# Products of ones ahead of the convolution, taps loaded by GpSimd's queue, nine residual tiles, and both additions ahead of the next input

## The chip, the cores and the metric

The kernel runs on the eight cores of one Trainium2 chip. Each core gets two of the sixteen images and works alone; nothing is exchanged. The time is the device time of the slowest core in microseconds, and the median of several runs is compared.

## What is computed

Per image, three depthwise convolutions (7x7, 5x5, 3x3) of the same input are added, a squeeze-and-excite gate is computed from the mean of every channel, and a 1x1 convolution over the gated channels is added to the input:

```
xm = dwconv7(x) + dwconv5(x) + dwconv3(x)          # with their biases
y  = sigmoid(relu(mean(xm) @ fc1_w.T + fc1_b) @ fc2_w.T + fc2_b)
out = einsum('nchw,oc->nohw', xm * y, w1x1) + b1x1 + x
```

x is 16 x 64 x 256 x 256 in float32. The gate needs the mean over the whole image, so the 1x1 convolution of an image can't begin before its depthwise convolution is finished.

## The kernel before

The three kernels are added into one of 7x7, and the depthwise convolution becomes products on TensorE. A table of weights for a pair of channels (whi and wlo, the upper and lower part of the float32 value) is made from a "box" that is read from HBM. The boxes come from `slides_scratch`, which the kernel writes itself at its start: GpSimd adds k5 and k3 into k7 (L337, L339), seven copies put the taps into `stage` (L346), and SP stores stage to HBM (L288) and loads boxes from it (L273, `load_box`). For the first two pairs a shortcut exists: `in_first` holds raw tables that VectorE adds (`first_box`, L452 and L454). The channels of an image are 32 pairs; x(p) is the input of pair p (544.5 KB, `load_x`, L260). VectorE splits x into hi and lo (`x_hi` L460, `x_lo` L466; for odd pairs of the second image GpSimd does the latter, L370). `conv(p)` is 36 products of 512 columns (L605): hi with whi, hi with wlo, lo with whi. ScalarE takes the result from PSUM to Y and sums it (`evacuate`, L405).

The work goes in steps t = 0 to 31 of two pairs each. Step t of the second image (t = 16 to 31) also makes output tile u = t - 16 of the first image: VectorE transposes a part of Y (`z_in`, L475), TensorE multiplies it with the gated 1x1 weights (`mix`, L626), VectorE adds the product, the bias and the residual tile of x (`add(u, 0)` and `add(u, 1)`, L483) in place, and GpSimd's queue stores the 1 MB tile (`store_out`, L243). Output tiles 16 to 31, of the second image, come after the last pair, in the tail; ScalarE's queue stores them. Residual tiles are loaded by SP (`load_res`, L282) into NR = 7 buffers: four of xres and, for the tail, three in the memory of xT, hi and lo. With seven buffers load u waits for the store of the tile that had its buffer before. On TensorE mix(u) stands after the even pair of its step (pair 2t), but mix(0) stands after pair 33, because the gate is computed meanwhile.

Each engine runs its own instructions in the order written, and SP issues its DMAs in order, so a load that waits for a semaphore holds all behind it. VectorE's order in a step is x_hi(2t+2), x_lo(2t+2), add(u,0), x_hi(2t+3), add(u,1), the transposes of tile u+1, x_lo(2t+3) (L539 to L556). SP's order is in L301 to L322. GpSimd begins with memsets of ones, whi, stage and wlo (L330 to L333) and then waits for the taps; they are loaded on SP's queue behind first_raw[0] (L252) and on ScalarE's behind x(0) (L418).

TensorE's `setup_products` (L568) come between pair 0 and pair 1.

Of the kernel before, what the change touches and what calls it, by code (L numbers as in the profile page):

```python
# [9 lines left out]
def conv_se_kernel(nc, blocks, resid, first, w7, b7, w5, b5, w3, b3, fc1_w, fc1_b, fc2_w, fc2_b, w1x1, b1x1, out):  # L10
    f32 = mybir.dt.float32
    f32r = mybir.dt.float32r
# [24 lines left out]
    BS = 6  # L37
# [10 lines left out]
    with ctx:  # L48
# [16 lines left out]
        boxes = sb("boxes", [P, BS, 2 * BOX])  # L65
        whi = sb("whi", [P, 2, 2 * TAB], f32r)
        wlo = sb("wlo", [P, 2, 2 * TAB], f32r)
# [82 lines left out]
        NR = 7  # L150
# [29 lines left out]
        RES = [xres[:, k] for k in range(4)] + [late[:, Z * k:Z * k + Z] for k in (0, 1, 3)]  # L180
# [3 lines left out]
        for u_ in range(N * STEPS):  # L184
            late_order = (0, 1, 2, 4, 3, 5, 6)
            b_ = u_ % 4 if u_ < TAIL else late_order[(u_ - TAIL) % NR]
            loads[b_] += 1

            res_buf.append((b_, loads[b_], stores[b_] or pooled[b_], stores[b_] == 0))
            if u_ < TAIL:  # L190
                pooled[b_] += 1
            else:
                stores[b_] += 2 if u_ >= N * STEPS - 2 else 1
# [55 lines left out]
        def _(sp):  # L249
            sp.dma_start(first_raw[0], first[0]).then_inc(first_loaded[0], 16)  # L250
            for dst, src in ((k7, w7[:, 0]), (k5, w5[:, 0])):
                sp.dma_start(dst, src).then_inc(kern_loaded, 16)  # L252
# [48 lines left out]
            for t in range(N * STEPS):  # L301
                u = t - STEPS
                load_box(2 * t + 5)
                load_x(2 * t + 4)
                load_box(2 * t + 6)
                load_x(2 * t + 5)
                if t == N * STEPS - 1:

                    sp.wait_ge(conv_done, 2 * NP - 6)
                    load_res(TAIL + 3)  # L310
                if u >= 0:
                    load_res(u + 3)
                if t in (STEPS // 4, STEPS // 2, 3 * STEPS // 4):
                    load_res(t * 4 // STEPS - 1)

            load_res(TAIL + 4)

            sp.wait_ge(conv_done, 2 * NP - 2)
            load_res(TAIL + 5)
            sp.wait_ge(conv_done, 2 * NP)  # L320
            for u in range(TAIL, N * STEPS):
                load_res(u + 6)  # L322
# [6 lines left out]
        def _(pool):  # L329
            nc.gpsimd.memset(ones[:, :], 1.0).then_inc(consts_made, 1)  # L330
            nc.gpsimd.memset(whi[:, :, :].bitcast(f32).rearrange("p a e -> p (a e)"), 0.0).then_inc(tabs_zeroed, 1)
            nc.gpsimd.memset(stage, 0.0).then_inc(stage_zeroed, 1)
# [52 lines left out]
        def _(act):  # L385
# [32 lines left out]
            act.dma_start(k3, w3[:, 0]).then_inc(kern_loaded, 16)  # L418
# [28 lines left out]
        def _(dve):  # L447
# [91 lines left out]
            for t in range(N * STEPS):  # L539
                u = t - STEPS  # L540
                if 2 * t + 2 < NP:
                    x_hi(2 * t + 2)
                    x_lo(2 * t + 2)
                if u >= 0:
                    add(u, 0)
                if 2 * t + 3 < NP:
                    x_hi(2 * t + 3)
                if u >= 0:
                    add(u, 1)
                if (t + 1) % STEPS and u >= 0:  # L550
                    z_in(u + 1, 0)
                    z_in(u + 1, 1)
                if 2 * t + 3 < NP:
                    x_lo(2 * t + 3)
                if (t + 1) % STEPS == 0:
                    gate_head((t + 1) // STEPS)  # L556
# [9 lines left out]
        def _(pe):  # L566
# [63 lines left out]
            def sum_parts(n):  # L630
                pe.wait_ge(se_step, 5 * n - 3)

                need(pe, out_done, 2 * STEPS * (n - 1))
                mm(ps_se[:, 0:R], ones[:, :], part[:, :], start=True, stop=True).then_inc(se_sum, 1)

# [93 lines left out]
```

## Time and profile before

| | us |
|---|---|
| median of 3 runs | 441.5 (441.1 to 443.34) |
| the profiled execution | 441.08 |
| its span, slowest core | 439.3 |
| spans of the eight cores | 434.7 to 439.3 |
| TensorE products busy | 392.7 (89%) |
| VectorE busy | 274.3 (62%) |
| ScalarE busy | 120.0 (27%) |
| GpSimd busy | 111.9 (25%) |
| HBM read and written | 78.32 and 34.31 MB, 256 GB/s over the span |

Busy times are those of the core that ended last. The page divides the span into 40 slices, lists groups of instructions by their line in the kernel and follows the chain of waits back from the last instruction. PE is TensorE's products, PEld its weight loads, DVE VectorE, ACT ScalarE, POOL GpSimd, SP the SyncE; a name with q at its end is the queue of that engine. A high busy share of TensorE does not say that it runs at its full pace.

### The profile page before, as it was taken

To read this page: it belongs to the slowest core of one execution; us is meant where nothing else is said; L and a number is where in the kernel's file an instruction comes from. 1 tells how busy PE (TensorE), PEld (TensorE's weight loads), DVE (VectorE), ACT (ScalarE), POOL (GpSimd) and SP (SyncE) were. 2 spreads that over 40 slices of the span, in tenths; PEclk is the share of its full clock that TensorE was granted. 3 is DMA by queue.
4 is the path that set the end of the run, shared out by engine and by line. 5 is a ranking of instruction groups with operands and counts; after the bars stand their busy time and mean duration, and the time that the engine had idled before them with its cause. 6 is when DMAs were issued, how large, how long until landed. Compare 5 with 4: busy or idle time off the path is not lost.

```text
span 439.3 us, 8081 instructions; the slowest of 8 cores (434.7 to 439.3 us)
## 1 busy us (share of the span) xinstructions
PE 392.7 (89%) x3344; PEld 256.9 (58%) x3344; DVE 274.3 (62%) x267; ACT 120.0 (27%) x327; POOL 111.9 (25%) x121
## 2 busy tenths in 40 slices
PE   1999999999999999999999999999998669887840
PEld 1778887887778876666666666666665212222200
DVE  3547444353534427996478675776653899997661
ACT  1134344343434343333333333333332000000000
POOL 5322212121121231444434434343333000000000
PEclk9999999999999999999999999999999696675565
DMA  6688565456447546889998999989978899999997
GB/s 177 144 221 253 179 223 182 136 209 203 138 141 263 184 127 225 275 251 283 306 316 284 301 295 319 326 301 310 296 279 263 288 346 280 333 330 317 317 397 287
DMA packets 38153, 113.17 MB, mean 258 GB/s; under 512 B 5092, under 2 KB 21092, under 8 KB 30180
## 3 DMA queue, kind: packets, MB, share of 16 engines
q1 hardware_dynamic: 32148, 78.38, 59.6%
q10 hardware_dynamic: 3664, 17.49, 11.0%
q0 software_dynamic: 2304, 16.78, 9.6%
q8 instruction: 26, 0.43, 0.4%
q14 instruction: 11, 0.09, 0.1%
HBM read 78.32 MB, written 34.31 MB: 256 GB/s over the span
## 4 chain that ended last, share of the span: by engine, by line
PE 78%; DMA 10%; DVE 6%; issue 1%; POOL 1%; DVEq 1%; ACT 0%; SPq 0%; POOLq 0%; ACTq 0%
PE ps_conv L605 67%; PE ps_mix L626 10%; DMA out_tiles<-xres 5%; DMA xres<-in_residual 4%; DVE zT L475 2%; DMA Y<-in_L_conv_w 2%; DVE late L475 2%; DVE xres L483 1%; DVE late L483 1%; PE ps_conv L626 1%; DVEq L48 1%; ACT Y L405 0%; POOL xres L346 0%; POOL Y L337 0%; POOL wlo L365 0%
## 5 line engine op out<-in xcount | busy, mean ns | idle before, releaser
L405 ACT ACTIVATE Y<-ps_conv,cbias 128x512 f32<-128x512 f32 x128 | 91.8, 733 | 208.5 <-PE ps_conv L605 193.5
L605 PE MATMUL ps_conv<-hi,whi 64*128 64x512 f32 (+1 forms) x768 | 117.9, 419 | 9.1 <-DVE hi L460 9.1
L460 DVE CAST hi<-xT 128x1089 fp32r<-128x1089 f32 x64 | 53.2, 831 | 105.6 <-PE ps_conv L605 63.1
L605 PE MATMUL ps_conv<-hi,wlo 64*128 64x512 f32 (+1 forms) x768 | 116.0, 414 | 0.9 <-POOL wlo L365 0.9
L605 PE MATMUL ps_conv<-lo,whi 64*128 64x512 f32 (+1 forms) x768 | 116.2, 415 | 0.0
L605 PEld LDWEIGHTS ps_conv<-hi,whi 64*128 64x128 f32 (+1 forms) x768 | 80.0, 189 | 41.0 <-ACT Y L405 13.0
L365 POOL TENSOR_TENSOR wlo<-boxes,whi 128x256 fp32r<-128x256 f32 x64 | 56.3, 880 | 163.4 <-ACT whi L394 163.2
L605 PEld LDWEIGHTS ps_conv<-hi,wlo 64*128 64x128 f32 (+1 forms) x768 | 81.4, 190 | 22.4 <-POOL wlo L365 1.6
L605 PEld LDWEIGHTS ps_conv<-lo,whi 64*128 64x128 f32 (+1 forms) x768 | 81.3, 189 | 21.2
L626 PE MATMUL ps_mix<-zT,w 32*64 32x512 f32 x768 | 64.8, 695 | 10.8 <-DVE zT L475 8.2
L466 DVE TENSOR_TENSOR lo<-xT,hi 128x1089 fp32r<-128x1089 f32 x48 | 64.8, 1350 | 1.7
L483 DVE SCALAR_TENSOR_TENSOR xres<-ps_mix,ob,xres 128x1024 f32<-128x1024 f32 x42 | 53.1, 1275 | 16.0 <-PE ps_mix L626 14.6
L475 DVE STREAM_TRANSPOSE zT<-Y 128x1024 f32<-128x1024 f32 x48 | 56.9, 1220 | 0.0
L626 PEld LDWEIGHTS ps_mix<-zT,w 32*64 32x64 f32 x768 | 19.4, 145 | 46.6 <-issue 37.6
L626 PE MATMUL ps_conv<-late,w 32*64 32x512 f32 x256 | 31.7, 849 | 8.4 <-DVE late L475 8.4
L370 POOL TENSOR_TENSOR lo<-xT,hi 128x1089 fp32r<-128x1089 f32 x16 | 37.5, 2342 | 0.0
L394 ACT ACTIVATE whi<-boxes 128x256 fp32r<-128x256 f32 x64 | 26.6, 416 | 8.4 <-DVE boxes L454 7.6
L626 PEld LDWEIGHTS ps_conv<-late,w 32*64 32x64 f32 x256 | 9.0, 170 | 31.1 <-issue 25.1
L405 ACT ACTIVATION_READ_ACCUMULATOR Y<-ps_conv,cbias 128x1 f32 x128 | 24.6, 192 | 0.0
L243 POOL DMA_DIRECT2D out_tiles<-xres x16 | 9.4, 585 | 58.0 <-DVE xres L483 54.4
L475 DVE STREAM_TRANSPOSE late<-Y 128x1024 f32<-128x1024 f32 x16 | 18.9, 1218 | 0.0
L483 DVE SCALAR_TENSOR_TENSOR xres<-ps_conv,ob,xres 128x1024 f32<-128x1024 f32 x10 | 12.3, 1271 | 4.1 <-DMA xres<-in_residual 4.1
(46 smaller groups left out, 41.6 us busy)
## 6 DMA issues: line engine op xcount, KB each, us to landing
xT<-in_blocks SPq DMA_DIRECT2D x63, 544.5 KB, 6.5
xres<-in_residual SPq DMA_DIRECT2D x26, 1024.0 KB, 12.2
out_tiles<-xres POOLq DMA_DIRECT2D x16, 1024.0 KB, 11.0
out_tiles<-xres ACTq DMA_DIRECT2D x8, 1024.0 KB, 19.0
boxes<-slides_scratch SPq DMA_DIRECT2D x124, 64.0 KB, 5.5
late<-in_residual SPq DMA_DIRECT2D x6, 1024.0 KB, 17.0
out_tiles<-late ACTq DMA_DIRECT2D x6, 1024.0 KB, 18.5
out_tiles<-xres ACTq DMA_DIRECT2D x4, 512.0 KB, 9.9
```

The costliest lines, as they stand in the source:

```text
L48: with ctx:
L243: eng.dma_start(out[u // STEPS, u % STEPS, :, part_ * k:part_ * k + part_], RES[b][:, part_ * k:part_ * k + part_]).then_inc((out_pooled i ...
L365: nc.gpsimd.tensor_tensor(inner(wlo, p), box_of(p), inner(whi, p).bitcast(f32), ALU.subtract).then_inc(wlo_done, 1)
L370: nc.gpsimd.tensor_tensor(lo[:, slot(p)], patch(p), hi[:, p % HS].bitcast(f32), ALU.subtract).then_inc(lo_pool, 1)
L394: nc.scalar.activation(inner(whi, p), box_of(p), ACT.Copy).then_inc(whi_done, 1)
L405: nc.scalar.activation(kept(n, c + a, h), ps_conv[:, (2 * p + a) % 4].rearrange("p (j m k) -> p m k j", j=JB, k=2), ACT.Identity, bias=cbi ...
L460: nc.vector.tensor_copy(hi[:, p % HS], patch(p)).then_inc(hi_done, 1)
L466: nc.vector.tensor_tensor(lo[:, slot(p)], patch(p), hi[:, p % HS].bitcast(f32), ALU.subtract).then_inc(lo_vec, 1)
L475: nc.vector.transpose(z_part(u, h), emptied(u, h)).then_inc(tz_done, 1)
L483: nc.vector.scalar_tensor_tensor(out=part_, in0=banks[:, 2 * b:2 * b + 2].rearrange("p t e -> p (t e)"), scalar=ob1[:, 0:1], in1=part_, op ...
L605: last = mm(ps_conv[:, (2 * p + a) % 4], taps, window, start=(k == 0 and rb == 0 and s == 0), stop=(k == 2 and rb == 1 and s == 2))
L626: last = mm(banks[C * j:C * j + C, q], w2[rows, h], z_part(u, h)[rows, NB * j:NB * j + NB], start=(h == 0), stop=(h == 1))
```

## The change

Five things are done. (1) TensorE gets six products of ones with ones, 512 columns each and in float32, ahead of pair 0; nothing reads their result. (2) The three loads of the taps move from SP's and ScalarE's queues to GpSimd's, between its memset of ones and its other memsets, of which stage's is now first. (3) BS goes from 6 to 8 boxes, and boxes, whi and wlo are put into one piece of memory, late2, of exactly two residual tiles. (4) NR goes from 7 to 9: the two new buffers are tile 7 (in the place of the boxes) and tile 8 (in the place of whi and wlo); the order of buffers in the tail is new, and SP's waits with it: load 19 waits for the last w_lo, load 20 for pair 62, loads 21 to 23 for pair 63. (5) On VectorE add(u,0) and add(u,1) come first in a step, ahead of x_hi and x_lo of the next pairs.

```diff
-    BS = 6
+    BS = 8
...
-        NR = 7
+        NR = 9
...
+        RES = ([xres[:, k] for k in range(4)] + [late[:, Z * k:Z * k + Z] for k in (0, 1, 3)]
+               + [late2[:, Z * k:Z * k + Z] for k in range(2)])
+        assert BS * 2 * BOX == Z and 8 * TAB == Z
...
-            late_order = (0, 1, 2, 4, 3, 5, 6)
+            late_order = (0, 1, 4, 7, 5, 6, 2, 8, 3)
...
             sp.dma_start(first_raw[0], first[0]).then_inc(first_loaded[0], 16)
-            for dst, src in ((k7, w7[:, 0]), (k5, w5[:, 0])):
-                sp.dma_start(dst, src).then_inc(kern_loaded, 16)
             sp.dma_start(first_raw[1], first[1]).then_inc(first_loaded[1], 16)
...
                 if t == N * STEPS - 1:
 
                     sp.wait_ge(conv_done, 2 * NP - 6)
-                    load_res(TAIL + 3)
                 if u >= 0:
                     load_res(u + 3)
                 if t in (STEPS // 4, STEPS // 2, 3 * STEPS // 4):
                     load_res(t * 4 // STEPS - 1)
 
+
+            sp.wait_ge(wlo_done, NP)
+            load_res(TAIL + 3)
+            sp.wait_ge(conv_done, 2 * NP - 2)
             load_res(TAIL + 4)
-
-            sp.wait_ge(conv_done, 2 * NP - 2)
-            load_res(TAIL + 5)
             sp.wait_ge(conv_done, 2 * NP)
+            for u in range(TAIL + 5, TAIL + 8):
+                load_res(u)
             for u in range(TAIL, N * STEPS):
-                load_res(u + 6)
+                load_res(u + 8)
...
             nc.gpsimd.memset(ones[:, :], 1.0).then_inc(consts_made, 1)
+            for dst, src in ((k7, w7[:, 0]), (k5, w5[:, 0]), (k3, w3[:, 0])):
+                pool.dma_start(dst, src).then_inc(kern_loaded, 16)
+            nc.gpsimd.memset(stage, 0.0).then_inc(stage_zeroed, 1)
             nc.gpsimd.memset(whi[:, :, :].bitcast(f32).rearrange("p a e -> p (a e)"), 0.0).then_inc(tabs_zeroed, 1)
-            nc.gpsimd.memset(stage, 0.0).then_inc(stage_zeroed, 1)
...
-            act.dma_start(k3, w3[:, 0]).then_inc(kern_loaded, 16)
...
                 u = t - STEPS
+
+                if u >= 0:
+                    add(u, 0)
+                    add(u, 1)
                 if 2 * t + 2 < NP:
                     x_hi(2 * t + 2)
                     x_lo(2 * t + 2)
-                if u >= 0:
-                    add(u, 0)
                 if 2 * t + 3 < NP:
                     x_hi(2 * t + 3)
-                if u >= 0:
-                    add(u, 1)
...
+            pe.wait_ge(consts_made, 1)
+            for _ in range(6):
+                mm(ps_mix[:, 3], ones[:, :], bass.AP(ones, 0, [[P, P], [0, 4], [1, P]]), start=True, stop=True)
```

## Rows read from the trace of the kernel before

**Rows 1.** The head of the page.

```profile
span 439.3 us, 8081 instructions; the slowest of 8 cores (434.7 to 439.3 us)
```

**Rows 2.** The list of cores: span in us, mean granted clock.

```profile
core 4: 439.3 us, clock 0.929
core 5: 435.2 us, clock 0.933
...
core 7: 439.2 us, clock 0.930
```

**Rows 3.** The chain that ended last, core 4: start us, us, what.

```profile
1.81 7.13 DMA Y<-in_L_conv_w
...
12.91 5.49 PE ps_conv L605 x24
...
334.24 4.77 PE ps_conv L605 x36
...
387.98 23.05 DMA out_tiles<-xres
```

**Rows 4.** Timeline of the start, core 4: start us, us, engine, line.

```profile
4.28 0.94 POOL L333 MEMSET wlo<- 128x1024 f32 x1
...
9.06 2.93 PE L605 MATMUL ps_conv<-hi,whi 64*128 64x512 f32 x12 [9.06 <-DVE hi L460]
...
22.72 0.42 ACT L394 ACTIVATE whi<-boxes 128x256 fp32r<-128x256 f32 x1 [0.76 <-DMA boxes<-slides_scratch]
...
23.64 0.19 PEld L605 LDWEIGHTS ps_conv<-hi,whi 64*128 64x128 f32 x1
```

**Rows 5.** DMA issues: what, engine, count, KB each, median us to landing.

```profile
Y<-in_L_conv_fc_w ACTq DMA_DIRECT2D x1, 1.0 KB, 2.8
```

**Rows 6.** The chain of core 7, last pair of the convolution.

```profile
337.63 4.77 PE ps_conv L605 x36
```

**Rows 7.** Timeline around the first mix, core 4.

```profile
166.25 0.72 DVE L460 CAST hi<-xT 128x1089 fp32r<-128x1089 f32 x1
...
168.90 2.00 PE L626 MATMUL ps_mix<-zT,w 32*64 32x512 f32 x32
...
171.00 1.28 DVE L483 SCALAR_TENSOR_TENSOR xres<-ps_mix,ob,xres 128x1024 f32<-128x1024 f32 x1 [2.70 <-PE ps_mix L626]
...
174.03 2.36 DVE L475 STREAM_TRANSPOSE zT<-Y 128x1024 f32<-128x1024 f32 x2
...
176.31 2.27 DVE L460 CAST hi<-xT 128x1089 fp32r<-128x1089 f32 x1
```

**Rows 8.** Windows after the convolution, of core 1, then of core 2.

```profile
339.00:339.50 0.50, 0.28 (x2) 0.28 (x2) 0.50 (x2) 0.00 (x0) 0.00 (x0) 0.72 1.16 246
...
346.50:347.00 0.50, 0.00 (x0) 0.00 (x0) 0.50 (x1) 0.13 (x1) 0.00 (x0) 0.56 0.39 164
```

**Rows 9.** Timeline of the end and the tail, core 4.

```profile
328.53 0.33 SPq L282 DMA_DIRECT2D xres<-in_residual  x1
...
329.13 0.58 POOL L243 DMA_DIRECT2D out_tiles<-xres  x1 [5.23 <-DVE xres L483]
...
342.76 2.90 SPq L282 DMA_DIRECT2D xres<-in_residual  x2
...
353.06 2.43 DVE L483 SCALAR_TENSOR_TENSOR xres<-ps_conv,ob,xres 128x1024 f32<-128x1024 f32 x2
```

**Rows 10.** Windows of core 4; the last three columns: clock, DMA share, GB/s.

```profile
320.00:326.60 6.60, 6.60 (x70) 4.02 (x68) 2.97 (x3) 1.81 (x5) 2.62 (x2) 1.00 0.94 370
326.60:331.40 4.80, 4.80 (x40) 3.62 (x39) 4.51 (x5) 1.80 (x5) 2.17 (x3) 1.00 0.11 43
...
344.00:346.00 2.00, 1.45 (x16) 0.67 (x24) 2.00 (x5) 0.00 (x0) 0.00 (x0) 0.50 0.52 70
...
350.00:437.00 87.00, 57.89 (x465) 15.03 (x448) 68.94 (x59) 0.00 (x0) 0.00 (x0) 0.69 1.00 334
```

**Rows 11.** Windows of core 5, the same columns.

```profile
326.60:331.40 4.80, 4.80 (x54) 3.12 (x58) 3.03 (x3) 2.11 (x7) 3.73 (x3) 1.00 0.62 169
```

More of the change, by code:

```diff
@@ L64, in conv_se_kernel @@
         lo = nc.alloc_sbuf_tensor_at("lo", [P, XS, XN], f32r, offset=room)
-        boxes = sb("boxes", [P, BS, 2 * BOX])
-        whi = sb("whi", [P, 2, 2 * TAB], f32r)
-        wlo = sb("wlo", [P, 2, 2 * TAB], f32r)
+        room2 = -(-nc.sbuf_base // 32) * 32
+        late2 = sb("late2", [P, BS * 2 * BOX + 8 * TAB])
+        boxes = nc.alloc_sbuf_tensor_at("boxes", [P, BS, 2 * BOX], f32, offset=room2)
+        whi = nc.alloc_sbuf_tensor_at("whi", [P, 2, 2 * TAB], f32r, offset=room2 + 4 * BS * 2 * BOX)
+        wlo = nc.alloc_sbuf_tensor_at("wlo", [P, 2, 2 * TAB], f32r, offset=room2 + 4 * BS * 2 * BOX + 16 * TAB)
         xres = sb("xres", [P, 4, Z])
@@ L177, in lo_of @@
             return (lo_pool, by_pool) if p in pool_pairs else (lo_vec, p + 1 - by_pool)
-        RES = [xres[:, k] for k in range(4)] + [late[:, Z * k:Z * k + Z] for k in (0, 1, 3)]
+        RES = ([xres[:, k] for k in range(4)] + [late[:, Z * k:Z * k + Z] for k in (0, 1, 3)]
+               + [late2[:, Z * k:Z * k + Z] for k in range(2)])
+        assert BS * 2 * BOX == Z and 8 * TAB == Z
         TAIL = LAST * STEPS
```

## Prediction, before the changed kernel ran

> **What bounds the kernel now.** I read the page's head first [rows 1]. The span of the profiled execution is 439.3 us, and its own time is 441.08 us, so 1.8 us lie around the span; the median of the three runs shown is 441.5, 0.4 above the profiled one. The list of cores comes next [rows 2]: core 4 ends last at 439.3, its neighbour core 5 ends at 435.2, and core 7 at 439.2.
>
> The chain of waits then splits the time [rows 3]. At the start it goes over the kernels of the convolution that arrive by DMA (7.13 us until 8.94), over GpSimd's preparation, and reaches TensorE at 12.91. From there to the end of the convolution at 339.01 (334.24 + 4.77) TensorE never waits, apart from less than 1 us. After it the chain is one of stores, loads and additions: one store of an output tile alone stands in it with 23.05 us. So there are three stretches: a start bound by a chain of small steps, a middle bound by TensorE, a tail of 100 us bound by transfers. In the tail the DMA engines are busy 1.00 of the time from 350 to 437 at 334 GB/s [rows 10]; only before 350 are there holes.
>
> A caution from the cores: core 7 ends its convolution at 342.40, 3.4 us after core 4 [rows 6], and still ends its span 0.1 us earlier [rows 2]. A few us of TensorE time on one core are not carried one to one to the end.
>
> **Start: taps by GpSimd's queue and the products of ones.** Before, k7 and k5 are issued on SP's queue behind the first raw table, k3 on ScalarE's behind x(0). Both of these are hundreds of KB. They land at 8.94. A small load with nothing large ahead of it on its queue, the 1 KB of fc weights, lands in 2.8 us [rows 5]. GpSimd now issues three DMAs right after the memset of ones. One issue takes 0.58 us on its timeline for a whole tile [rows 9]; three are 1.7 us, and the last leaves at about 2.7. Landing lies between 2.7 + 2.8 = 5.5 and 2.7 + 7.1 = 9.8. The issues are paid by GpSimd itself: its three memsets, which ended at 5.22 (4.28 + 0.94) [rows 4], end at 7.0. I take 7.1 for the start of the sum of kernels in place of 9.01. VectorE's work on the first tables is then beside it and may stretch it by some 0.4, so the steps behind (kernels, stage, w_lo(0), stores of slides, loads of boxes) move up by 1.5 us; the bounds are +2.0 and -0.8. SP is rid of two issues, so first_raw[1] and x(1) leave 1.2 earlier; what they take of the bandwidth from x(0) is small, since all three are queued before 3.5 anyway: nothing, at most 0.3.
>
> The Trainium skill speaks against this part: the page Trainium Kernel Development and Optimization (Key Constraints) says that DMAs from the three issuing engines run on the same 16 engines and interleave, and that issuing from several engines saves only the sequencer's time. By that rule the taps would land no earlier than 8.9 and this part would give nothing; 7.1 us against 2.8 us for small loads speaks for waiting in the queue itself.
>
> The products of ones: six calls, each of 512 columns in f32, which the trace would show as twelve instructions (mix has 16 calls and shows 32). The nearest row is mix: 32 such instructions in 2.00 us [rows 7], on tiles of 32 x 64, eight of which fill the array; four instructions per tile in 1.93 are 0.48 us each. A product over the whole array has no neighbour beside it, so twelve cost 5.8 us at the full pace and 11.6 us at half. They start at 1.1 and end between 6.9 and 12.7. TensorE's first real products start at 9.06 now [rows 4]. Their pace is the point: the 24 after 12.91 take 5.49 us, 0.229 each, the last 36 of the convolution take 4.77, 0.132 each [rows 3]. The pace changes at 19.5 on core 4, after 6.6 us of nearly unbroken products, and only at 26 on core 7. With the same delay counted from 1.1, the products of ones turn fast by 7.7 with 56% done and end at 10.2; x(0)'s first twelve run to 11.7, about when w_lo(0) comes (12.87 - 1.5 = 11.4).
>
> What is late next: the boxes of pair 2. They go over stage, slides in HBM and back, and w_hi(2) waits for them and ends at 23.14, while TensorE loads its first weights of pair 2 at 23.64 [rows 4]. So the faster pace of pairs 0 and 1 (3 to 4 us) gains only these 0.5 us, and the 1.5 us of the taps move the boxes too: 23.89 becomes about 21.9, **2.0 us** earlier on core 4. On cores that stay at the slow pace until 26, as 7, it is about 5. If taps bring nothing, 0.5; if all goes well, 2.5.
>
> **Middle: the additions ahead of the input.** In a usual step mix(u) ends, then come add(u,0), add(u,1) (2.43 together, as in the tail [rows 9]) and x_hi(2t+2) (0.72 [rows 7]): 3.3 us with the waits, while TensorE has the 4.6 us of pair 2t+1 ahead. Cost zero, with 1.3 us of cover; the two transposes (2.36 [rows 7]) end 7.7 us after mix(u), and mix(u+1) wants them at 9.2. What is queued behind the waiting add(u,0) on VectorE is the input of the next pairs, and TensorE waits for it if the addition is late by over 1.3 us. Stores of image 0 leave 1 to 3 us earlier, because no cast stands between the two additions.
>
> One step is different: step 16. mix(0) is put after pair 33 (in all others mix comes after the even pair), and the next thing on TensorE is pair 34, whose x_hi is in the same step of VectorE. Before, x_hi(34) was done at 166.97 and mix(0) at 170.90 [rows 7]. After, it stands behind both additions, which begin at 171.0: 171.0 + 2.4 + 0.7 = 174.1. TensorE stands still for 3.2 us. mix(1) waited 0.9 for its transposes; that wait goes. Net **+2.4 us**. The granted clock can fall in the pause: after the end of the convolution it falls 2.5 us later on core 1 and 4.8 on core 2 [rows 8], within 3.2 us on four of the eight cores, and returns after 4 to 5 us of products. A fall costs half of such a stretch, 2.2 us. With half of the cores hit I add **+1.1**; the bounds of this term are 0 and 2.2.
>
> **Tail: nine residual tiles.** Before, load 17 leaves at 328.53, store 14 at 329.13, and then load 18 waits for store 14 to land: 342.76 [rows 9]. Everything behind it on SP, loads 20, 21 and 22, waits too, until 345.2 to 346.7. The windows show it: from 326.6 to 331.4 the DMA engines are busy 0.11, from 344 to 346 they are busy 0.52 [rows 10]. That is 4.3 + 1.0 = 5.2 us of engine time unused just ahead of a stretch that is busy 1.00. After: store 14 leaves at 325.8, as its additions no longer wait for x(62); load 18 goes to late[0] at once; load 19 goes to the place of the boxes when w_lo(63) is done (330.5), load 20 after pair 62 (332.3), loads 21, 22 and 23 at the end of pair 63. Over 10 tiles are on their way between 326 and 350, where 8 were, so both holes fill but for 1.2 us (a transfer's first bytes come some 2 us after its issue). Gain **-4.0 us**. The bounds: -2, if core 5, whose own holes lie 2 us aside [rows 11], only gives back what it had while core 4 stood still; -6.5, if the loads that move ahead of the first store also run at the 370 GB/s seen from 320 to 326.6 [rows 10]: 22.2 us at 370 are 8.2 MB where 6.0 were moved, and 2.2 MB at 334 are 6.5 us. Enough work: VectorE alone needs 4.8 us a tile (2.43 + 2.36), 72 us for the last 15 tiles after 351, so it would be done at 423; it is not the bound.
>
> The page HBM Reference of the Trainium skill (Specifications, TRN2) gives the two cores of a domain about 358 GB/s each. By it core 4 could move 8.0 MB between 327.8 and 350 where it moved 6.0, and the tail would gain 6 us at most; core 4 exceeded that figure for 6 us, at 370 GB/s from 320 to 326.6 [rows 10].
>
> **The sum.** -2.0 + 2.4 + 1.1 - 4.0 = -2.5 us, on 441.08 gives 438.6, and with the 0.4 of the median **439.0**.
>
> **Rivals.** (a) *The tail's holes are not worth their time*: both cores of a pair compete, and what core 4 fills core 5 loses. For it: core 5 ran at 169 GB/s in core 4's hole, against it: 169 is half of the 334 that a busy core moves [rows 10, 11]. Tail -1.5: 441.5. (b) *The start gives nothing*, because the queue is not what delays the taps, or the products of ones hold TensorE until 12.7: start 0 to -0.5, so 440.7. This is also the case in which the ones do not do what they are for. (c) *Slower*: the additions hold back the input in every step. The place is add(u,0) ahead of x_hi(2t+2) in steps 17 to 30; it decides from 1.3 us of lateness on (a residual that lands late, or operations of VectorE stretched beside GpSimd's: one cast took 2.27 instead of 0.72 [rows 7]). With 0.5 us a step over 14 steps it is +7: 439.0 + 7 = 446. Against it: no addition in the convolution waits for its residual, and GpSimd's subtraction falls after 7.4 us of the step, when VectorE is nearly through. (d) *More in the tail*: -2.5 + 2.4 - 6.5 = -6.6, with no fall of the clock, gives 434.9.
>
> **Chances.** The forecast 0.42, in a range of its own of 437.3 to 440.8; (a) 0.15, (b) 0.12, (c) 0.11, (d) 0.14 (434 to 437.3); 0.06 for what I don't see. The range that reaches to (a) and (b) and half of (d) is 435.3 to 443.0. A difference of 0.5% (2.2 us) is about what a measurement of this kernel can tell from no change. Faster than 439.3 means most of the forecast (0.30), (d) and a little of the others: 0.50; within 0.5%: 0.36; slower: 0.14.
>
> **What would show it.** The kernels' sum on GpSimd at about 7, first weights of pair 2 at about 22, conv products at 0.13 each from pair 0 on. A gap of 3 us on TensorE ahead of pair 34, none elsewhere. No window below 0.5 of DMA share between 329 and 430. What would make it wrong: taps landing after 9, gaps in steps 17 to 30, or an end of the convolution near 340 with the holes filled and the end of the span unmoved.

## The result, and the profile after

Over twenty runs of each kernel, one after the other on the same chip, the changed kernel has a median of 443.34 us and the kernel before 441.08. The ratio is 1.0043, interval 1.0025 to 1.006: a little slower, where I forecast 439.0 in 435.3 to 443.0. Ratios and mean spans, here and below, are taken from fast runs alone, without slow ones such as two of the kernel before (457.68 and 459.27 us), so a ratio is not quite the quotient of the medians. The profiled execution took 444.14 us, and its last core is again core 4.

The list of cores of the changed kernel (span in us, mean granted clock) answers to [rows 2]:

```profile
core 2: 432.9 us, clock 0.943
core 3: 435.4 us, clock 0.933
core 4: 442.3 us, clock 0.926
core 5: 438.6 us, clock 0.926
```

The cores now lie 9.4 us apart, where they were 4.6 apart. The slowest moved by +3.0; the mean of the eight, 437.0 before, is 437.6. I split each core's span at the start of mix(0) and at the end of the convolution, both of which stand in its chain of waits. Means of the eight cores (core 4 in brackets), from one profile of each kernel:

| | until mix(0) | mix(0) to end of convolution | tail |
|---|---|---|---|
| before | 168.6 (169.0) | 170.05 (170.05) | 98.4 (100.3) |
| after | 169.0 (169.3) | 174.9 (179.6) | 93.7 (93.4) |
| forecast | -2.0 | +3.5 | -4.0 |
| found | +0.4 (+0.3) | +4.9 (+9.6) | -4.7 (-6.9) |

"Found" is after less before. The middle before is 170.05 on every core; that makes it a good ruler.

**The start.** The timeline of core 4 after the change answers to [rows 4]; columns are start, duration, engine and line, and in brackets the idle time before and its releaser:

```profile
1.01 7.10 PE L646 MATMUL ps_mix<-ones 128*128 128x512 f32 x12 [1.01 <-POOL ones L336]
1.33 1.70 POOL L338 DMA_DIRECT2D Y<-in_L_conv_w  x3 [0.37 <-issue]
...
6.40 0.97 POOL L341 MEMSET wlo<- 128x1024 f32 x1
...
9.43 1.76 PE L612 MATMUL ps_conv<-hi,whi 64*128 64x512 f32 x12 [1.31 <-DVE hi L467]
9.64 1.05 POOL L345 TENSOR_TENSOR Y<-Y 64x25 f32<-64x25 f32 x1 [2.27 <-DMA Y<-in_L_conv_w]
...
13.27 0.80 PE L612 MATMUL ps_conv<-hi,wlo 64*128 64x512 f32 x2 [2.08 <-POOL wlo L373]
...
23.60 0.42 ACT L402 ACTIVATE whi<-boxes 128x256 fp32r<-128x256 f32 x1 [1.59 <-DMA boxes<-slides_scratch]
24.08 1.33 PEld L612 LDWEIGHTS ps_conv<-hi,whi 64*128 64x128 f32 x12 [0.18 <-issue]
```

The three issues cost what I took (1.70 us), and the memsets end at 7.4. But the kernels' sum still waits 2.27 us for the taps and begins at 9.64, not at 7.1. The issues of the changed kernel, with the median us to landing in the last column, say where that goes; before, the same three took 5.9, 7.1 and 6.3:

```profile
Y<-in_L_conv_w POOLq DMA_DIRECT2D x1, 12.2 KB, 6.6
Y<-in_L_conv_w POOLq DMA_DIRECT2D x1, 6.2 KB, 6.8
Y<-in_L_conv_w POOLq DMA_DIRECT2D x1, 2.2 KB, 7.1
```

The products of ones work at first: the twelve real ones after them take 1.76 us where they took 2.93. Then TensorE waits 2.08 us for w_lo(0), and in the windows of core 4 (clock, DMA share and GB/s last) the granted clock is at its lower level, 1.2 GHz, for most of the 5 us that follow:

```profile
9.40:11.20 1.80, 1.76 (x12) 1.20 (x12) 1.77 (x3) 0.00 (x0) 1.41 (x3) 1.00 0.22 54
...
13.20:18.50 5.30, 5.23 (x26) 4.16 (x27) 2.83 (x5) 0.00 (x0) 2.35 (x10) 0.54 0.66 149
...
171.30:174.50 3.20, 0.00 (x0) 0.00 (x0) 3.17 (x4) 0.00 (x0) 0.45 (x1) 1.00 0.77 233
174.50:177.50 3.00, 2.97 (x16) 2.70 (x18) 3.00 (x3) 0.00 (x0) 1.10 (x3) 0.60 0.84 344
177.50:180.50 3.00, 3.00 (x22) 2.40 (x20) 1.98 (x2) 0.00 (x0) 1.90 (x1) 0.83 0.04 16
```

Pair 2 begins at 24.08, 0.4 us later than before. **The pause of step 16** is in the last three windows: no product from 171.3 to 174.5, then a granted clock of 0.60 and 0.83. The timeline of core 4 there:

```profile
169.18 2.00 PE L633 MATMUL ps_mix<-zT,w 32*64 32x512 f32 x32
...
171.28 2.47 DVE L490 SCALAR_TENSOR_TENSOR xres<-ps_mix,ob,xres 128x1024 f32<-128x1024 f32 x2 [4.70 <-PE ps_mix L633]
173.67 0.72 DVE L467 CAST hi<-xT 128x1089 fp32r<-128x1089 f32 x1
...
174.53 2.52 PE L612 MATMUL ps_conv<-hi,whi 64*128 64x512 f32 x12 [3.35 <-DVE hi L467]
```

Both additions, one cast, 3.35 us of waiting: as drawn. **What was not drawn** stands 150 us further on. The chain of waits of core 4 (start, us, what):

```profile
180.70 1.93 PE ps_mix L633 x32
182.63 9.20 PE ps_conv L612 x72
...
285.67 12.02 DMA out_tiles<-xres
...
303.46 21.47 DMA xT<-in_blocks
...
324.95 0.73 DVE hi L467
...
326.98 4.17 PE ps_mix L633 x32
331.15 11.03 PE ps_conv L612 x72
342.18 1.93 PE ps_mix L633 x32
344.11 4.77 PE ps_conv L612 x36
```

A step is 1.93 + 9.20 = 11.13 us, one like the next, until the input of a pair comes late: it is 21.47 us on its way. Then mix takes 4.17 instead of 1.93 and the 72 products 11.03 instead of 9.20; the step before is 1.6 us too long. Core 4 loses 5.7 us in this way and core 5 1.8.

Core 6 also has a longer middle, 1.2 us above the usual, but no late input. Its chain has the excess in pair 34, right behind the pause, where core 4 took 6.17 us for the same products; the granted clock of core 6 stayed low for longer (0.50 until 180.0, then 0.74 until 182.5):

```profile
175.13 7.33 PE ps_conv L612 x36
```

VectorE had waited for x in the kernel before too: sixteen times by over 0.3 us on core 4 between mix(0) and the end of the convolution, the longest here. None of these waits reached TensorE.

```profile
323.59 0.89 DVE L460 CAST hi<-xT 128x1089 fp32r<-128x1089 f32 x1 [4.54 <-DMA xT<-in_blocks]
```

**The tail** is what I hoped for. Windows of core 4 after, for [rows 10]:

```profile
326.60:331.40 4.80, 4.42 (x34) 1.21 (x36) 2.78 (x4) 1.79 (x5) 2.38 (x2) 0.72 1.03 302
331.40:350.00 18.60, 17.43 (x140) 12.19 (x138) 8.56 (x8) 4.37 (x12) 4.34 (x4) 0.89 0.98 321
350.00:437.00 87.00, 59.42 (x514) 17.10 (x514) 75.85 (x71) 0.88 (x4) 0.00 (x0) 0.75 1.00 333
```

The hole with a DMA share of 0.11 is full, and the later one is gone: the share is 0.98 from 331.4 to 350.

### The profile page after: what moved, and what is told of

It reads as the page before. It is cut to its first block, busy times and chain, and to the rows that moved or that the text cites. A ratio compares the mean times of both kernels' runs of the same rounds, so it can differ in the third digit from the quotient of the medians.

```text
span 442.3 us, 8106 instructions; the slowest of 8 cores (432.9 to 442.3 us)
## 1 busy us (share of the span) xinstructions
PE 399.0 (90%) x3356; PEld 274.1 (62%) x3356; DVE 264.6 (60%) x267; ACT 119.6 (27%) x327; POOL 107.7 (24%) x124
## 4 chain that ended last, share of the span: by engine, by line
PE 70%; DVE 12%; DMA 9%; issue 3%; SPq 1%; POOL 1%; DVEq 0%; ACT 0%; POOLq 0%; ACTq 0%
PE ps_conv L612 59%; PE ps_mix L633 9%; DMA xT<-in_blocks 5%; DVE zT L482 3%; DMA out_tiles<-xres 3%; DVE late L482 3%; DVE xres L490 3%; DVE late L490 2%; PE ps_conv L633 2%; DMA Y<-in_L_conv_w 2%; SPq L277 1%; ACT Y L413 0%; POOL xres L354 0%; DVE hi L467 0%; DVEq L48 0%
## 5 line engine op out<-in xcount | busy, mean ns | idle before, releaser
L612 PE MATMUL ps_conv<-hi,whi 64*128 64x512 f32 (+1 forms) x768 | 111.8, 421 | 4.7 <-DVE hi L467 4.7
L612 PE MATMUL ps_conv<-hi,wlo 64*128 64x512 f32 (+1 forms) x768 | 110.4, 418 | 2.1 <-POOL wlo L373 2.1
L612 PE MATMUL ps_conv<-lo,whi 64*128 64x512 f32 (+1 forms) x768 | 109.0, 414 | 0.0
L612 PEld LDWEIGHTS ps_conv<-hi,whi 64*128 64x128 f32 (+1 forms) x768 | 79.3, 190 | 34.3 <-ACT Y L413 11.4
L373 POOL TENSOR_TENSOR wlo<-boxes,whi 128x256 fp32r<-128x256 f32 x64 | 51.3, 801 | 193.1 <-ACT whi L402 193.1
L467 DVE CAST hi<-xT 128x1089 fp32r<-128x1089 f32 x64 | 46.4, 724 | 78.3 <-PE ps_conv L612 59.2
L490 DVE SCALAR_TENSOR_TENSOR xres<-ps_mix,ob,xres 128x1024 f32<-128x1024 f32 x40 | 49.5, 1276 | 59.9 <-PE ps_mix L633 59.9
L473 DVE TENSOR_TENSOR lo<-xT,hi 128x1089 fp32r<-128x1089 f32 x48 | 63.8, 1329 | 1.7
L633 PE MATMUL ps_conv<-late,w 32*64 32x512 f32 x256 | 29.6, 801 | 6.4 <-DVE late L482 6.3
L490 DVE SCALAR_TENSOR_TENSOR late<-ps_conv,ob,late 128x1024 f32<-128x1024 f32 x10 | 12.2, 1258 | 0.0
## 6 DMA issues: line engine op xcount, KB each, us to landing
out_tiles<-late ACTq DMA_DIRECT2D x2, 512.0 KB, 12.7
```

The costliest lines, as they stand in the source:

```text
L373: nc.gpsimd.tensor_tensor(inner(wlo, p), box_of(p), inner(whi, p).bitcast(f32), ALU.subtract).then_inc(wlo_done, 1)
L467: nc.vector.tensor_copy(hi[:, p % HS], patch(p)).then_inc(hi_done, 1)
L473: nc.vector.tensor_tensor(lo[:, slot(p)], patch(p), hi[:, p % HS].bitcast(f32), ALU.subtract).then_inc(lo_vec, 1)
L490: nc.vector.scalar_tensor_tensor(out=part_, in0=banks[:, 2 * b:2 * b + 2].rearrange("p t e -> p (t e)"), scalar=ob1[:, 0:1], in1=part_, op ...
L612: last = mm(ps_conv[:, (2 * p + a) % 4], taps, window, start=(k == 0 and rb == 0 and s == 0), stop=(k == 2 and rb == 1 and s == 2))
L633: last = mm(banks[C * j:C * j + C, q], w2[rows, h], z_part(u, h)[rows, NB * j:NB * j + NB], start=(h == 0), stop=(h == 1))
```

## Experiments

"Middle" is from mix(0) to the end of the convolution in what follows. The splits are means of the eight cores of one profiled execution, and ratios are to the kernel before on the same chip. The experiments ran on several chips, so ratios are compared here and not times. A single profile can be a lucky one: those of `add_only` (442.31 us), `add_but_first` (436.61) and `tiles_only` (437.92) are 2.5 to 2.7 us below the medians of their runs.

**The additions alone** (`add_only`, on the kernel before):

```
+                if u >= 0:
+                    add(u, 0)
+                    add(u, 1)
                 if 2 * t + 2 < NP:
                     x_hi(2 * t + 2)
                     x_lo(2 * t + 2)
-                if u >= 0:
-                    add(u, 0)
...
-                if u >= 0:
-                    add(u, 1)
```

> The kernel before with one edit: both additions of a step ahead of x_hi and x_lo of the next pairs. Theory A (the additions cost the convolution its unbroken run: a pause of 3.3 us ahead of pair 34 and a fall of the clock behind it): from the start of mix(0) to the end of the convolution 173 to 174 us on most cores where it was 170.05 on all eight, the tail as before (98 us in the mean), the time +3 to +5 us, 444 to 446. Theory B (the late inputs seen on two cores of the changed kernel come from the additions too): one or more cores show a second wait of TensorE for x_hi in the last five steps, and the time is above 446. Rival C (the additions are free beside the earlier stores, and the loss is made elsewhere): 170.05 stays, the time is within 1 us of before.

Measured: 444.8 us, ratio 1.0081 (1.0045 to 1.0116). The middle is 173.9 to 174.0 on seven cores and 175.1 on one, against 170.05: +3.9. The one core has its extra 1.1 us in pair 34 (7.30 us), as core 6 had after the change. No core has a late input in this profile, so theory B found no support. The loss is larger than that of the whole change; the tail, 97.1, is 1.3 us shorter than before.

**All but the step of mix(0)** (`add_but_first`: the changed kernel with the old order in step 16 alone):

```
-                if u >= 0:
+                if u > 0:
                     add(u, 0)
                     add(u, 1)
...
                     x_lo(2 * t + 2)
+                if u == 0:
+                    add(u, 0)
...
+                if u == 0:
+                    add(u, 1)
```

> The changed kernel with one edit: in step 16 VectorE keeps the old order, in the other fifteen the additions stay first. Theory A: no pause ahead of pair 34, no fall of the clock, from mix(0) to the end of the convolution 170.05 on cores without a late input; the tail stays at 93 to 95 us; the time falls by 4 us against the changed kernel, to 438 to 440, which is below the kernel before. Theory B: late inputs in the last steps stay on some cores, so the gain is only 1 to 3 us. Rival C: no difference to the changed kernel.

Measured: 439.19 us, ratio 0.9955 (0.9926 to 0.9985). The middle is 170.04: the cost of the new order sits in step 16 and in no other, which is rival (c) gone. No input was late in this profile, though the taps, the ones and the nine tiles are all in it.

**All but the additions** (`all_but_add`: the changed kernel with the old order in every step):

> The changed kernel with VectorE's old order in all steps. Theory A: the same as with the old order in step 16 alone, 438 to 440, from mix(0) to the end of the convolution 170.05. Theory B (the additions first in the fifteen other steps are what makes inputs late): this one is faster than the kernel with the old order in step 16 alone by 1 us or more, and no core waits for x_hi after pair 33. Rival D (late inputs come from nine tiles or the order of loads): late inputs here too.

Measured: 441.28 us, ratio 1.0007 (0.9971 to 1.0043); start 168.6, middle 170.2, tail 96.3. With the new order in steps 17 to 31 (`add_but_first`) the tail is 92.8. So there the additions are no neutral move: 3.5 us of tail come with it in these two profiles. Part of it can be seen in when store 14 leaves, 327.4 here and 326.3 there on core 4. Theory A, the same time as `add_but_first`, missed, though the two intervals overlap a little. Two cores have late inputs, by 0.3 and 0.6 us.

**The nine tiles alone** (`tiles_only`: BS = 8, late2, NR = 9 and SP's new waits, on the kernel before):

> The kernel before with nine residual tiles, eight boxes and SP's new waits, nothing else. Theory A: tail 93 to 95 us in the mean of the cores where it was 98.4, the middle 170.05, the start as before, the time 436.5 to 438. Rival D: inputs late on some cores, middle above 170.05 there, the time 439 to 441. Rival E (the tail's gain is bound to the later end of the convolution, as the late cores 2 and 7 of before had the shorter tail): tail above 96 us, the time 439 to 441.

Measured: 440.58 us, ratio 0.9988 (0.9963 to 1.0014); tail 95.2 against 98.4. The tiles alone shorten the tail by 3.2 us in the profile and the time by much less; theory A's 436.5 to 438 missed. One core has late inputs (1.6 us), with the old start and the old order.

**The pause without the fall of the clock** (`pause_filled`, on the changed kernel; the three products write PSUM that nothing reads):

```
                     mix(u)
+                    if u == 0:
+                        pe.wait_ge(evac_done, 2 * PAIRS + 2)
+                        for _ in range(3):
+                            mm(ps_conv[:, 0], ones[:, :], bass.AP(ones, 0, [[P, P], [0, 4], [1, P]]), start=True, stop=True)
```

> The changed kernel with three more products of ones (512 columns, float32, result unused) on TensorE between mix(0) and pair 34, where it stood still for 3.3 us. Theory A (the pause costs 3.3 us, less 0.9 for the wait of mix(1) that goes, and the fall of the clock behind it another 1.5 us): the clock does not fall, pair 34 takes 4.7 us as in the one core of the changed kernel whose clock stayed, and from mix(0) to the end of the convolution there are 172.4 to 172.9 us on all cores without a late input, where 173.95 was usual. Rival F (the 1.5 us of pair 34 are VectorE's, not the clock's): 173.9 stays. Time: 1 us less than the changed kernel.

The timeline of core 0 in this kernel shows the filling, and a real wait of only 0.58 us behind it:

```profile
172.06 2.00 PE L633 MATMUL ps_mix<-zT,w 32*64 32x512 f32 x32
173.99 2.84 PE L662 MATMUL ps_conv<-ones 128*128 128x512 f32 x6
176.55 0.72 DVE L467 CAST hi<-xT 128x1089 fp32r<-128x1089 f32 x1
177.41 0.98 PE L612 MATMUL ps_conv<-hi,whi 64*128 64x512 f32 x5 [0.58 <-DVE hi L467]
```

Measured: 442.2 us, ratio 1.0009 (0.9983 to 1.0036). The middle is 172.87 on six cores, where it is 173.97 after the change. So the pause is 172.87 - 170.05 = 2.8 us and the fall of the clock 1.1 on a core of the usual kind. The other two cores have late inputs, 5.0 and 1.2 us of them.

**The ones alone** (`ones_only`, on the kernel before: the six products ahead of pair 0):

> The kernel before with the six products of ones ahead of pair 0. Theory A (they bring pair 0's first twelve products to the full pace, but the wait for w_lo(0) lets the clock fall again on most cores, and where it doesn't the boxes of pair 2 are late): mix(0) starts at 167 to 170 on every core, none at 172 as cores 2 and 7 of before; the mean of mix(0) within 0.5 us of 168.0; the time within 1 us of before. Rival G (they save the 2 to 3 us of the slow pace): mean of mix(0) at 166 or less, time -2 us.

Measured: 441.95 us, ratio 1.0008 (0.999 to 1.0027). The two cores that began mix(0) at 172 now begin at 169.2 or before, the other six some 1 us later: the mean is 168.6, as before. The middle is over 170.05 on five cores, by 0.6 to 2.0, all of it late inputs in the last steps.

**The taps alone** (`taps_only`, on the kernel before: the three loads by GpSimd's queue and the new order of memsets):

> The kernel before with the taps on GpSimd's queue and stage's memset first. Theory A (small packets wait among the large transfers whatever queue they come from, so the taps land 7 us after their issue, and their issue is later than before): the sum of the kernels starts at 9.0 to 10.5 on the cores, where it was 7.1 to 9.4 before; mean of mix(0) later by 0.5 to 1.5 us; the time +0 to +1.5 us. Rival H (the changed kernel's late taps come from TensorE's products of ones or chance): the sum starts at 7 to 7.5.

Measured: 442.27 us, ratio 1.0023 (1.0007 to 1.0039). The kernels' sum begins at 9.6 to 10.8 us; before it was 6.7 to 9.4, mean 8.0. The part that I had at -1.5 us costs about 1. In the profile it is 0.6 at the start and 0.6 of late inputs, which five cores have.

**The two good parts** (`middle_and_tail`, on the kernel before: nine tiles, and the additions first in all steps but 16):

> The kernel before with nine residual tiles and with the additions first in all steps but 16; the start is that of before. Theory A (the new start costs 1 us): mean of mix(0) 168.0, 170.05 to the end of the convolution, tail 93 us, the time 437.5 to 438.5, 0.5 to 1 us below the changed kernel with the old order in step 16. Rival G (the new start is worth something): 440 or above.

Measured: **436.52 us, ratio 0.9903 (0.9871 to 0.9935)** in six runs, the fastest version here. Start 168.7, middle 170.04, tail 93.3. It differs from `add_but_first` only in having the old start. By the ratios it is 0.5% faster (some 2.3 us), measured on another chip, and the intervals (up to 0.9935, from 0.9926) just touch.

**With the ones again** (`ones_middle_tail`: `middle_and_tail` and the six products ahead of pair 0):

> Nine residual tiles, additions first in all steps but 16, the start of before and the six products of ones. Theory A: same time as without the ones, 436 to 438, with no core of which mix(0) starts at 171 or later. Rival G: 1 us or more faster than without them.

Measured: 440.07 us, ratio 0.9966 (0.9941 to 0.9991). The start is 1.0 us shorter (167.7), and yet by the ratios it is slower than without them, against theory A; one core loses 3.9 us in the middle to late inputs.

**Is it the queue or the traffic that delays the taps?** (`taps_alone`, on `taps_only`: the first large loads are held until the taps are in)

```
+            sp.wait_ge(kern_loaded, 3 * 16)
             sp.dma_start(first_raw[0], first[0]).then_inc(first_loaded[0], 16)
...
+            act.wait_ge(kern_loaded, 3 * 16)
             act.dma_start(patch(0), blocks[0, 0]).then_inc(x_loaded[0], 16)
```

> Measures the disputed landing by itself: taps on GpSimd's queue as in the change, and first_raw[0] (SP) and x(0) (ScalarE), with all behind them, issued only after the taps have landed. Theory A (the taps wait among the packets of the large transfers, whichever queue issued them): the taps land within 2 to 3 us of their last issue, at about 5 us, where they land at 9.6 to 11.2 in the changed kernel; everything after starts 4 us later, so the time is 3 to 5 us longer. Rival I (GpSimd's queue itself is slow with rows of under 200 bytes): they still land at 8 or later.

Its list of issues, the same three rows as above:

```profile
Y<-in_L_conv_w POOLq DMA_DIRECT2D x1, 12.2 KB, 2.0
Y<-in_L_conv_w POOLq DMA_DIRECT2D x1, 6.2 KB, 1.9
Y<-in_L_conv_w POOLq DMA_DIRECT2D x1, 2.2 KB, 1.9
```

The same queue, the same loads: 2.0 us in place of 6.6 to 7.1. The sum begins at 7.41 on every core, right behind the memsets. The delay is the traffic. (Its one time is 446.72 us; the large loads come later, and the first products with them, at 12.86 us on core 0. Six of its cores have late inputs, of up to 2.8 us.)

**Taps ahead of the large loads** (`taps_first`, on `middle_and_tail`, with the queues of before):

```
+            for dst, src in ((k7, w7[:, 0]), (k5, w5[:, 0])):
+                sp.dma_start(dst, src).then_inc(kern_loaded, 16)
             sp.dma_start(first_raw[0], first[0]).then_inc(first_loaded[0], 16)
-            for dst, src in ((k7, w7[:, 0]), (k5, w5[:, 0])):
-                sp.dma_start(dst, src).then_inc(kern_loaded, 16)
...
+            act.dma_start(k3, w3[:, 0]).then_inc(kern_loaded, 16)
             act.dma_start(patch(0), blocks[0, 0]).then_inc(x_loaded[0], 16)
-            act.dma_start(k3, w3[:, 0]).then_inc(kern_loaded, 16)
```

> Nine residual tiles, additions first in all steps but 16, and the taps on their old queues but ahead of the large transfers: k7 and k5 on SP before first_raw[0], k3 on ScalarE before x(0). Theory A: the kernels' sum starts at 5.5 to 7 on every core instead of 6.4 to 9.2, mean of mix(0) 167 to 168 instead of 168.7, the large transfers leave 0.5 to 1.2 us later, and the time is 0 to 1 us below that of the same kernel with the old order of loads, 436 to 437. Rival I (small rows land at 7 to 9 whatever stands ahead of them): no gain, the time +0.5 to +1 us.

Measured: 442.95 us, ratio 1.0009 (0.9985 to 1.0033), where I had expected 436 to 437. The sum begins at 5.3 on seven cores and 5.5 on one, 2.6 us earlier than in `middle_and_tail`, but mix(0) at 168.2 only 0.4 earlier, all cores within 167.4 to 168.7. Late inputs on five cores then take 5.6 to 6.9 us each. The timeline of core 2 of this kernel, casts only, shows four of them, each behind a wait for its x:

```profile
298.02 0.73 DVE L468 CAST hi<-xT 128x1089 fp32r<-128x1089 f32 x1 [2.39 <-DMA xT<-in_blocks]
...
308.97 0.73 DVE L468 CAST hi<-xT 128x1089 fp32r<-128x1089 f32 x1 [4.18 <-DMA xT<-in_blocks]
...
322.10 0.73 DVE L468 CAST hi<-xT 128x1089 fp32r<-128x1089 f32 x1 [1.60 <-DMA xT<-in_blocks]
...
333.34 0.73 DVE L468 CAST hi<-xT 128x1089 fp32r<-128x1089 f32 x1 [1.10 <-DMA xT<-in_blocks]
```

**Both at the start** (`taps_first_ones`: the same with the six products):

> The same with the six products of ones. Theory A: with w_lo(0) 2 us earlier the wait after pair 0's first twelve products is short, the clock does not fall in it, and no core starts mix(0) after 169; the time is within 1 us of the kernel without the ones, since the boxes of pair 2 bound the start of pair 2. Rival G: 1 to 2 us faster, the fastest of all.

Measured: 442.9 us, ratio 0.9999 (0.9971 to 1.0026). mix(0) comes at 169.9, so the two do not add; cores 0 and 1 lose 7.0 and 7.5 us in the middle, the other six nothing.

**Less traffic** (`taps_first_light` and `changed_light`: loads 4 to 15 of the residual bring 64 of 2048 columns, the order of everything unchanged; most of the residual of image 0 is left out of the output):

```
-                sp.dma_start(RES[b], resid[u // STEPS, u % STEPS]).then_inc(res_loaded[b], 16)
+                n = 64 if 4 <= u < TAIL else Z
+                sp.dma_start(RES[b][:, 0:n], resid[u // STEPS, u % STEPS][:, 0:n]).then_inc(res_loaded[b], 16)
```

> The kernel with the taps ahead of the large loads, in which five of eight cores lost 5.6 to 6.9 us to late inputs in the last steps of the convolution, with the loads of residual tiles 4 to 15 cut to 64 of 2048 columns (image 0's output then lacks most of its residual; that is left out on purpose to take the traffic away). Theory J (the inputs are late because a step's traffic of 3.5 MB in 11.1 us is what a pair of cores can just move, and two cores in phase get less of it): with 2.5 MB a step no core waits, whatever the phase of the pairs, 170.05 us from mix(0) to the end of the convolution on all eight. Rival K (the inputs are late because SP issues them late, behind its waits for stores to land): the waits stay on the pairs that are in phase.

> The changed kernel with the same cut of the residual loads (image 0's output lacks most of its residual). Theory J: 172.9 to 174 us from mix(0) to the end of the convolution on all eight, that is the pause and the clock's fall alone, no core near 179.6. The tail as in the changed kernel, 93 to 95 us. Rival K: cores of a pair in phase are still above 175.

Windows from 260 to 300 us on core 2, of `taps_first`:

```profile
260.00:300.00 40.00, 39.16 (x355) 26.80 (x352) 24.80 (x25) 12.60 (x35) 14.64 (x14) 1.00 0.96 283
```

and of `taps_first_light`:

```profile
260.00:300.00 40.00, 40.00 (x380) 26.82 (x384) 25.67 (x25) 13.66 (x38) 15.53 (x14) 1.00 0.76 229
```

With the DMA share down from 0.96 to 0.76 the middle is 170.05 on all eight cores, where five were late, and the one time is 434.49. In `changed_light` (438.87) it is 173.9 to 174.0 on six cores, 172.9 on one where the clock did not fall, and 174.9 on core 4, which has the extra in pair 34 (7.08 us), so this too is the clock: the pause stays, and VectorE waits 0.3 us or more for x on no core, where it had waited so four times on core 4. The traffic is the cause of the late inputs. (Both tails are 2 to 4 us shorter as well, 91.0 and 90.6 in the mean; I had expected 93 to 95 in `changed_light`.)

Less traffic also lets stores land sooner, and SP waits for a store before it issues the loads behind. So is x issued late, or long on its way? The changed kernel's own trace answers. SP issues the last load of x 145.2 us after mix(0) on the late cores 4 and 5, and 145.2 us after it on cores 1, 3 and 7, which have no late input. But from issue to landing, as a median of the four loads of x between 298 and 318 us, it takes 21.9 and 20.0 us on cores 4 and 5, and 14.0 and 15.0 on cores 6 and 7; from 230 to 280 us it was 14.9 and 14.5, 12.9 and 13.3. In `changed_light` core 4 has 5.2. The time on the way grows first; SP is not late there. In `taps_first` core 5 issues its last load on time too (141.3 us after mix(0), 141.2 on cores 0, 1 and 4) and is still 5.6 us late; cores 2, 3 and 6 issue it 5 to 6 us later, when most of their loss is already made.

**When does it strike?** The late cores tend to be neighbours, 2p and 2p+1. In the fourteen profiles of full traffic (before, after and twelve experiments) I took for each of the four pairs how far apart its two cores begin mix(0), and whether one of them loses over 0.2 us to late inputs. Of the 19 pairs under 1.0 us apart 16 have, of the 19 from 1.0 to 1.75 us four, of the 18 over 1.9 us none. Before the change the four pairs lay 2.0, 5.3, 2.1 and 5.8 us apart and none was late. After it they lie 1.4, 1.6, 0.3 and 0.3 apart, and of the last two one is late, cores 4 and 5. This is a correlation over kernels that differ in other things, with bounds that I drew after seeing the data; in no run was a core shifted by itself. It does not show that one core of a pair slows the other.

**The mean core in the timed runs.** Each timed run lists the spans of its cores. Against the kernel before on the same chip, the mean span moves by +3.5 us in `add_only`, -1.8 in `tiles_only`, -0.8 in `all_but_add`, -2.9 in `add_but_first`, -4.3 in `middle_and_tail`, +0.3 in `ones_only` and +1.3 in `taps_only`. The slowest core lies 2.7 to 3.1 us above that mean in the kernel before, 3.0 in `middle_and_tail`, 3.9 in `taps_first`, 4.7 in `taps_first_ones` and 4.8 in `ones_middle_tail`: where late inputs are large in the profile, the slowest core tends to fall behind in the timed runs too. `pause_filled`, with 5.0 us on one core of its profile and 3.2 in its runs, shows that one profile is not every run.

## Why the prediction was wrong, point by point

The 0.4 us that I added for the median came from three runs; over twenty the median of the kernel before is 441.08.

**Start, -2.0: failed, +0.4 found.** The step that failed is "I take 7.1 for the start of the sum of kernels", with the sentence that 7.1 us against 2.8 speaks for waiting in the queue itself. The 2.8 us row was of a load issued at another time, at 9.54 us, when x(0) had landed; what differed was the traffic around it, as `taps_alone` shows (2.0 us in place of 6.6 on the same queue). Landing at 9.57 on core 4 was within my 5.5 to 9.8, and I chose the wrong end. Nor could the sum have begun at 7.1: with the taps landed early it begins at 7.41, behind the memsets. On core 4 the sum moved by 0.6, inside my bounds, but in the mean of the cores by 2.4, from 8.0 to 10.4, outside them: on four cores it had begun at about 7 before, and core 4, with 9.01, was one of the late ones. The rule that I had weighed and set aside, from the Trainium skill, Trainium Kernel Development and Optimization (Key Constraints), that the three issuing engines share the same 16 DMA engines, held: 6.6 to 7.1 us on GpSimd's queue against 5.9 to 7.1 on the others. The ones end at 8.1, inside 6.9 to 12.7, and give the faster first twelve products. The clock falls again in the wait for w_lo(0), which I had down as over at 11.4 and which lasts to 13.27; and pair 2 is bound by its boxes, as said. This is rival (b) and somewhat worse. One profile puts the new start at +0.4; the timed means put it higher, at 1.3 (`taps_only`) plus 0.3 (`ones_only`), and at 1.4 between `middle_and_tail` and `add_but_first`.

**Middle, +2.4 and +1.1: right in mechanism and nearly in size.** The pause is 2.8 us net: TensorE stands still for 3.35 where I had 3.2, and of the 0.9 us that mix(1) waited some 0.3 stay when the clock does not fall (mix(1) and its wait take 2.23 us in `pause_filled`, not 1.93). The fall costs 1.1 us on six cores, 2.3 on core 6 and nothing on core 2. I had taken half of the cores at 2.2; the mean came out at the same 1.1, which is luck. The sum is 3.9 in the mean, for 3.5.

**Late inputs: no term at all.** I looked for what the additions would hold back and found 1.3 us of cover; they are never late. What has little cover is x itself. The windows from 260 to 300 have a DMA share of 0.94 on core 4 already before, at 311 GB/s; after, its cores 4 and 5 move 284 and 285. My row for it was the end of the convolution, which had come without a wait of TensorE on all eight cores; I read this as slack. VectorE's waits for x, up to 4.54 us on core 4, stood in the same trace: after that longest one the cast was done at 324.48, 3.2 us ahead of its pair on TensorE. That was the slack, and on the late cores x takes 5 to 7 us longer to land. The price is 0.9 us in the mean and 5.7 us on core 4, which sets the time of this profile. In the timed runs it shows only a little as spread: the slowest core of the changed kernel is 3.5 us above the mean of its eight (441.0 and 437.6), that of the kernel before 2.7 to 3.1 in the three large sets beside the experiments. Nor is it bound to one part of the change: `tiles_only`, `taps_only` and `ones_only` have late inputs, `add_but_first` has none.

**Tail, -4.0: near, -4.7 found** (-6.9 on core 4, whose convolution ended 9.9 us later; it overlaps more of its loads with it). What I had mis-sized is who earns it: `tiles_only` has -3.2, and the earlier additions, which I priced at zero with stores "1 to 3 us earlier" as a remark, bring a further 1.9 (`middle_and_tail`) to 3.5. By the timed means the tiles are worth 1.8 us and the additions in steps 17 to 31 some 2.0 to 2.4. The total came out near because two misses offset each other.

**The rivals.** (a), a tail of -1.5, is not ruled out for the tiles by themselves: the profile of `tiles_only` has -3.2, its timed mean -1.8. (c) gave a slower kernel by 0.5 us a step; a slower kernel came, by another mechanism. The terms as found are +0.4 at the start, +4.9 in the middle (3.9 of pause and clock, 0.9 of late inputs, before rounding) and -4.7 in the tail: +0.6 for the mean core of the profile, where I had -2.5. Most of the difference is the start. In this one profile the slowest core adds 2.4 more; in the timed runs it adds under 1.

## What to carry over

Where the DMA engines are over 0.9 busy beside a loop that TensorE bounds, as they are here, "no wait of TensorE in the trace" is no slack: look at the waits of the engine that takes the loads in, price a change of start times, and read all cores, since the slowest sets the time. A small load was late here beside the large ones, on any queue (5.9 to 7.1 us); ahead of them it landed in 2.0 to 4.0, but the kernel gained nothing by it (`taps_first`), so find out first what the start really waits for. When an order is changed in a loop, look for the one step whose neighbours differ: here one step of sixteen cost 3.9 us. Leaving it out turned a loss into a gain of 0.45% (`add_but_first`), and with the old start into one of 1% (`middle_and_tail`).

## What the runs showed of the hardware

- The same 12.2 KB load on GpSimd's queue took 6.6 us beside the large loads and 2.0 us with these held back.
- The granted clock reads 1.00 in the windows of the first 8 us, though the products of ones begin at half pace: their weight loads come 0.85 us apart until 4.5 us and 0.43 after. In the kernel before it reads 1.00 even from 13.0 to 18.4 us on core 4, where 24 products take 5.49 us, 0.229 each against 0.132 later. Early in a kernel the pace is to be read from the products.
- After a standstill of 3.35 us the clock was granted lower on seven of eight cores, for 1.1 us of loss on six and 2.3 on one, while 2.8 us were lost by the standstill itself. In the wait for w_lo(0) core 4 stood still for 2.08 us and went on at half pace; core 2 stood for 2.61 us and kept the full one.
- Each core wants some 3.47 MB per step of 11.13 us, 312 GB/s, where core 4 moved 334 at a DMA share of 1.00 from 350 to 437 us. On core 4 the loads of x after 230 us took 12 to 17 us to land before the change, and the last four 20 to 23 after it; with the residual loads cut they took 3 to 7 on all cores. Of pairs of cores under 1.0 us apart 16 of 19 had late inputs (0.3 to 7.5 us), of those over 1.9 us apart none of 18; this is a correlation. The Trainium skill, HBM Reference (Specifications, TRN2), has about 358 GB/s for each core of a pair; the demand is under it, and the waits come all the same. No run here shows whether the memory, the core's DMA engines, or the loads and stores queued ahead are what gives way.
